# Group edges, opening, expert pick, biases on VectorE, second layer's first and last group, last stage's normalization and fillers, and one late clearing of semaphores

### What is the reference?

```python
mod = silu(c) @ wmod                       # shifts, scales, gates of each layer
h = layernorm(x) * (1 + ca) + sa
# layer 0: 32 query heads, 8 key/value heads, 32 latent heads, width 128
q, k, v = h@w_q, h@w_k, h@w_v;  lq = h@w_lq;  lk = lq@w_lk;  lv = h@w_lv
q, k, lk = rope(q), rope(k), rope(lk)
x = x + ga * (causal(q, k, v) @ w_o + causal(q, lk, lv) @ w_lo)
h = layernorm(x) * (1 + cb) + sb
scores = softmax([h, ratio] @ gate_w + gate_b)     # 3 experts, top 2
j = top_idx[:, 0, i]        # the first token's picks serve the whole batch element
x = x + gb * sum_i top_val_i * (act_j(h @ w1[j] + b1[j]) @ w2[j] + b2[j])
# layer 1: causal attention, 32 query heads, 8 key/value heads, no rope
x = x + ga * causal(h@w_q, h@w_k, h@w_v) @ w_o
x = x + gb * ((silu(h @ W_gate.T) * (h @ W_up.T)) @ W_down.T)
```

### What was edited?

1. **Opening.** The Silu is applied to the row c before TensorE spreads it over the partitions; the spread halves are copied between the square roots in `rows_scalar`. The order of the first low halves, modulations and projections is changed.
2. **First steps.** Three of the first latent values' tiles are projected at s = -1, in wide banks, and the fourth at s = 0. The low halves of the first five rope items are made by VectorE (`first_low`) and no longer by GpSimd. The table of Exp is loaded at s = -1 by a one-column operation. In steps 1 and 3 the last transposes stand behind the projections.
3. **Group edges.** ScalarE makes the high copy of k ahead of the swap, the scalings and the weight copies; GpSimd does the low halves of weights that are already there between those of q and k.
4. **End of the latent stage.** GpSimd gates `acc` at step 63; the four additions are spread over steps 64 and 65; the last head's first two products are done unit by unit. Fillers are 128x512 matmuls (`keep_loaded`).
5. **Expert pick.** First layers run in the order 0, 2, 1. Expert 1's activations are written into the slot of whichever expert was not picked, and TensorE computes 8 instead of 12 tiles of the second layer, with w2 addressed by a register that is loaded from memory. The biases are added by VectorE, which also gates the last four pieces of w2; the bias matmuls and the weights' transposes are gone.
6. **Last attention.** Other orders in the first, second and last two groups; the last normalization is done here, right behind the output, with 14 `keep_loaded`; `gated_mlp` starts with 3 of them.
7. **Semaphores.** "wide", "last" and "mlp" leave theirs to "all", so there is one clearing and barrier at the end instead of four.

The 12 bias matmuls have made room for two register loads, and register instructions stand between the matmuls. The core of the diff:

```diff
+    def __init__(self, nc, name, cleared_by=None):
         self.nc, self.name, self.ctx, self.sems = nc, name, ExitStack(), []
+        self.cleared_by = cleared_by or self
...
+        self.cleared_by.sems.append(self.nc.alloc_semaphore(name=f"{self.name}_{name}"))
+        return self.cleared_by.sems[-1]
...
+def keep_loaded(pe, bank, left, right, times):
+    for _ in range(times):
+        pe.matmul(bank, left, right, start=True, stop=True, skip_group_check=True)
...
+            found += [("lv", 0, t) for t in {-1: range(TB - 1), 0: range(TB - 1, TB)}.get(s, ())]
...
+    first_ropes = [("q", 0, 0), ("k", 0, 0), ("lk", 0, 0), ("q", 1, 0), ("lk", 1, 0)]
...
+                if s == U - 1:
+                    for t in range(TB):
+                        pool.wait_ge(bank_free, use["wo", (U - DIRECT) // K - 1, t])
+                        pool.tensor_tensor(acc[:, t], acc[:, t], gates[:, 0, 0], ALU.mult).then_inc(gated, 1)
...
+                turning = [item for item in turning if item not in first_ropes]
+                meanwhile = 0 if len(turning) > 1 else 1
                 for piece in found[:meanwhile]:
                     split_low(piece)
                 for item in turning[:1]:
                     rope_low(item)
+                if s > 0:
+                    for piece in found[meanwhile:]:
+                        split_low(piece)
                 for item in turning[1:]:
                     rope_low(item)
-                for piece in found[meanwhile:]:
-                    split_low(piece)
-            for t in range(TB):
-                pool.wait_ge(bank_free, use["wo", (U - DIRECT) // K - 1, t])
-                pool.tensor_tensor(acc[:, t], acc[:, t], gates[:, 0, 0], ALU.mult).then_inc(gated, 1)
+                if s <= 0:
+                    for piece in found[meanwhile:]:
+                        split_low(piece)
...
-            act.wait_ge(c_spread, 1)
-            act.activation(silu_c[:], ps_x[:], ACT.Silu).then_inc(silu_done, 1)
-            norm.rows_scalar(act)
+            act.wait_ge(c_in, 16)
+            act.activation(c_row, c_row, ACT.Silu).then_inc(row_silu, 1)
+            def spread_silu(t):
+                if t in (1, 2):
+                    act.wait_ge(c_spread, t)
+                    act.activation(silu_c[:, t - 1], ps_x[:, t - 1], ACT.Copy).then_inc(silu_done, 1)
...
                 pT_high(s - 1, 1)
                 pT_high(s - 1, 2)
+                if s > 0:
+                    for item in turning[1:]:
+                        high(item)
+                    turning = turning[:1]
...
+                if s == -1:
+                    act.activation(exp_seed[:], ident[:, 0:1], ACT.Exp)
...
+            def first_low(item):
+                n = rope_place[item]
+                hi, lo = target(item)
+                dve.wait_ge(rope_hi, n)
+                dve.tensor_tensor(lo, turned[:, n % 2], hi.bitcast(F32), ALU.subtract).then_inc(first_rope_lo, 1)
...
+                    if s in (U, U + 1):
+                        add_gathered(t)
...
-                if s == STEPS[-2]:
-                    for t in range(TB):
-                        add_gathered(t)
+                if s == U:
+                    add_gathered(1)
+                if s == U + 1:
+                    add_gathered(3)
...
+                if s == STEPS[-1]:
+                    for units in ((U - 2,), (U - 1,)):
+                        for h, t in found[:early]:
+                            out_product(h, t, units)
+                    found = found[early:]
+                    early = 0
...
+                filled = s in (1, 3)
                 transposes(s - 1, 1)
-                transposes(s - 1, 2)
+                if not filled:
+                    transposes(s - 1, 2)
...
+            next_norm.rows_tensor(pe, lambda t: keep_loaded(pe, ps_t[:, 0], oT.hi[:, last_unit % OS, 0:P],
+                                                            wo.hi[:, last_unit % WS, :], 4))
...
+    SEQUENCE = (0, 2, 1)
+    SLOTS = 2
...
+        w1, w2 = sc.split("w1", [P, 2, NC, D]), sc.split("w2", [P, E, FT, D])
...
+        gated_order = [n for n, (e, m, c) in enumerate(pieces) if m and e != 1]
+        vector_gated = [piece_n[1, 1, c] for c in range(NC)]
...
+                    if n == 3 * NC:
+                        sp.dma_start(b2[:], a["L0_ffn_b2"].partition_broadcast(P)).then_inc(b2_in, 16)
...
+                        if m == 2 * FT:
+                            act.wait_ge(slots_known, 1)
+                            slot = bass.ds(act.value_load(slots[0:1, 2:3], min_val=0, max_val=2), 1)
+                        to = aT.hi[:, place, f] if place < 2 else aT.hi[:, slot, f, :].rearrange("p a s -> p (a s)")
+                        act.activation(to, pre_bank(m), ACT.Copy).then_inc(a_hi, 1)
...
+                def gated_weights(n):
+                    dve.wait_ge(raw_in[n % RAW], 16 * (n // RAW + 1))
+                    dve.tensor_tensor(raw[:, n % RAW, :], raw[:, n % RAW, :], gate, ALU.mult).then_inc(w2_by_vector, 1)
...
+                gated_weights(vector_gated[1])
+                dve.wait_ge(slots_known, 1)
+                slot = bass.ds(dve.value_load(slots[0:1, 2:3], min_val=0, max_val=2), 1)
+                split_low(8, slot)
+                gated_weights(vector_gated[2])
+                split_low(9, slot)
+                gated_weights(vector_gated[3])
+                split_low(10, slot)
+                split_low(11, slot)
+                dve.wait_ge(b2_in, 16)
+                for e in range(E):
+                    dve.tensor_tensor(b2[:, e], b2[:, e], gate, ALU.mult).then_inc(b2_gated, 1)
...
+                def biases(t):
+                    for e in range(E):
+                        dve.wait_ge(b2_gated, e + 1)
+                        wait(dve, biased, E * t + e)
+                        dve.scalar_tensor_tensor(x[:, t], b2[:, e], weight[e][:, t:t + 1], x[:, t], ALU.mult,
+                                                 ALU.add).then_inc(biased, 1)
...
+                def out(i, t, expert, tiles):
...
+                        pe.wait_ge(a_lo, (E - 1) * FT + f + 1)
+                        w = [half.rearrange("p a d -> p (a d)") for half in w2[:, expert, f, :]]
+                        last = mm3(pe, ps_out[:, n % 3], aT[:, i, f, t * P:(t + 1) * P], w, f == 0, f == FT - 1)
+                    if tiles[-1] == FT - 1:
...
+                pre(2)
+                pe.wait_ge(slots_known, 1)
+                experts_of = [bass.ds(pe.value_load(slots[0:1, i:i + 1], min_val=i, max_val=i + 1), 1) for i in range(SLOTS)]
+                for tiles in (range(FT - 1), range(FT - 1, FT)):
+                    for t in range(3):
+                        out(0, t, experts_of[0], tiles)
+                out(0, 3, experts_of[0], range(FT))
                 for t in range(TB):
-                    last = pe.transpose(ps_misc[0:4, t * P:(t + 1) * P], weight[:, t, :], ident[:])
-                last.then_inc(turned_w, 1)
-                pre(2, range(1, FT))
-                biases()
-                for e in range(E):
-                    out(e)
-                next_norm.rows_tensor(pe)
+                    out(1, t, experts_of[1], range(FT))
+                next_norm.rows_tensor(pe, lambda t: keep_loaded(pe, ps_gate[:], aT.hi[:, 0, 0, 0:P], w2.hi[:, 0, 0, :],
+                                                                8 if t == TB - 2 else 0))
...
+    first_items = [("k", 0), ("vT", 0)]
+    order = first_items + [("q", 0), ("qT", 0), ("k", 1), ("v", 0)]
...
+                            act.wait_ge(w_in["g", 0], 16)
+                            for c in range(NC):
+                                act.activation(hT.hi[:, c], wide_weights["g", 0][:, c], ACT.Copy).then_inc(early_hi, 1)
...
                 dve.wait_ge(out_done, 1)
-                dve.tensor_tensor(x_own[:, 0], x_own[:, 0], gated, ALU.add).then_inc(out_done, 1)
+                dve.tensor_tensor(x_own[:, 0], ps_acc[:], x_own[:, 0], ALU.add).then_inc(out_done, 1)
+                next_norm.rows_vector(dve, lambda t: dve.wait_ge(out_done, 2))
...
+                        project(("k", 1), range(NC // 2))
+                        project(("qT", 0))
+                        project(("k", 1), range(NC // 2, NC))
                         project(("v", 0))
-                        project(("qT", 0))
...
+                        if g == GROUPS - 2:
+                            out_product(g - 1, 2)
+                            out_product(g - 1, 3)
+                        elif g >= 1:
+                            project(("vT", g + 1))
+                    scores(g + 1)
+                    if g == GROUPS - 2:
                         project(("vT", g + 1))
-                    scores(g + 1)
...
+                pe.wait_ge(early_hi, 1)
+                next_norm.rows_tensor(pe, lambda t: keep_loaded(pe, bank_of(("qT", GROUPS - 1)), hT.hi[:, 0, 0:P], hT.hi[:, 0, :], 14))
...
```

(5 more changed lines are left out.)

354 lines of the change are left out of this document (185 added, 169 removed).

### What does the profiler show before the change?

How to read it: one execution, slowest core, us unless ns; L and a number is a source line. 1 busy time by engine, 2 the same in 40 slices (tenths; PEclk the granted TensorE clock), 3 DMA queues, 4 the chain that set the end, 5 groups by cost and what they waited for, 6 DMA issues and landing times. The chain is left out here.

```text
span 1116.1 us, 17216 instructions; the slowest of 8 cores (1104.4 to 1116.1 us)
## 1 busy us (share of the span) xinstructions
PE 1051.5 (94%) x5318; PEld 889.1 (80%) x5318; DVE 662.6 (59%) x1660; ACT 737.5 (66%) x1680; POOL 647.8 (58%) x520
## 2 busy tenths in 40 slices
PE   6879999999999999999999999999899998999987
PEld 4668788788878878887887888788677877888876
DVE  5356657666765666675567566556665246554457
ACT  5588767766866876776587677757466146656464
POOL 3677647655674765567467556645358237756453
PEclk9899999999999999999999999999998777888887
DMA  8111313122131321313131111211142134554462
GB/s 246 44 42 59 104 44 90 58 91 85 44 104 43 109 72 57 95 35 117 31 109 49 51 52 49 76 30 38 38 120 85 57 83 131 148 150 122 114 189 97
DMA packets 77777, 93.67 MB, mean 84 GB/s; under 512 B 5908, under 2 KB 42644, under 8 KB 77688
## 3 DMA queue, kind: packets, MB, share of 16 engines
q1 hardware_dynamic: 77542, 92.51, 28.7%
q10 hardware_dynamic: 146, 0.07, 0.0%
HBM read 92.04 MB, written 0.26 MB: 83 GB/s over the span
## 5 line engine op out<-in xcount | busy, mean ns | idle before, releaser
L516 POOL TENSOR_TENSOR a_rope<-a_rope,a_sin 128x512 f32<-128x512 f32 x72 | 93.0, 1291 | 243.8 <-ACT a_rope L567 243.8
L586 ACT ACTIVATE a_prob<-a_prob,a_neg 128x384 f32<-128x384 f32 (+3 forms) x256 | 140.9, 553 | 29.6 <-DVE a_neg L750 28.7
L750 DVE CUSTOM_DVE_ANT_0 a_prob<-wide_ps_wide,a_mask 128x384 f32<-128x384 f32 (+3 forms) x256 | 115.6, 484 | 32.5 <-PE wide_ps_wide L66 26.0
L777 DVE TENSOR_TENSOR a_pT_lo<-a_ps_t,a_pT_hi 128x384 fp32r<-128x384 f32 (+1 forms) x192 | 110.9, 591 | 13.2 <-ACT a_pT_hi L595 11.3
L794 DVE SCALAR_TENSOR_TENSOR all_acc<-a_ps_x,a_inv,all_acc 128x512 f32<-128x512 f32 x116 | 86.8, 749 | 42.1 <-issue 40.4
L64 PE MATMUL a_ps_x<-a_wo_lo,a_oT_hi 128*128 128x512 f32 x256 | 109.0, 426 | 2.8 <-DVE all_x L794 2.1
L962 PE MATMUL a_ps_t<-all_ident,a_prob 128*128 128x128 f32 x640 | 93.3, 276 | 9.2 <-DVE a_pT_lo L777 6.1
L504 POOL TENSOR_TENSOR a_wo_lo<-wide_ring,a_wo_hi 128x512 fp32r<-128x512 f32 x65 | 84.2, 1296 | 29.9 <-ACT a_wo_hi L559 29.9
L66 PE MATMUL a_ps_x<-a_wo_hi,a_oT_hi 128*128 128x512 f32 x256 | 101.0, 394 | 0.0
L519 POOL TENSOR_TENSOR a_rope<-a_rope 128x512 f32<-128x512 f32 x72 | 94.5, 1313 | 11.0 <-POOL a_rope L516 0.9
L65 PE MATMUL a_ps_x<-a_wo_hi,a_oT_lo 128*128 128x512 f32 x256 | 100.8, 394 | 0.0
(11 more groups left out here) (396 smaller groups left out, 3177.0 us busy)
## 6 DMA issues: line engine op xcount, KB each, us to landing
wide_ring<-in_L_attn_w_q SPq DMA_DIRECT2D x64, 256.0 KB, 3.7
wide_ring<-in_L_attn_w_o SPq DMA_DIRECT2D x64, 256.0 KB, 2.7
all_x<-in_L_wmod SPq DMA_DIRECT2D x10, 1024.0 KB, 5.5
wide_ring<-in_L_attn_w_lv SPq DMA_DIRECT2D x32, 256.0 KB, 2.9
wide_ring<-in_L_attn_w_lo SPq DMA_DIRECT2D x32, 256.0 KB, 2.7
wide_ring<-in_L_ffn_w SPq DMA_DIRECT2D x24, 256.0 KB, 3.0
wide_ring<-in_L_attn_w_v SPq DMA_DIRECT2D x16, 256.0 KB, 3.3
wide_ring<-in_L_attn_w_k SPq DMA_DIRECT2D x16, 256.0 KB, 3.4
```

Of the source, the lines that this page charges most:

```text
L516: pool.tensor_tensor(swapped[:, n % 2], swapped[:, n % 2], k["sin"][:], ALU.mult).then_inc(sin_done, 1)
L586: act.activation(row, row, ACT.Exp, bias=neg[:, u % 2, i:i + 1], scale=-1.0, accum_out=total[:, u % 4, i:i + 1]).then_inc(exp_done, 1)
L750: dve.tensor_tensor_reduce(prob[:, u % 2, SCORE_AT[i]:SCORE_AT[i] + (i + 1) * P], ps_s[:, bank, at:at + (i + 1) * P], k["mask"][:, S - (i ...
L777: dve.tensor_tensor(pT.lo[:, part], ps_t[:, (3 * u + pc) % 2, 0:part.stop - part.start], pT.hi[:, part].bitcast(F32), ALU.subtract).then_i ...
```

### How long did it take before?

| | us |
|---|---|
| runs | 1117.57, 1201.57, 1108.95 (median 1117.57) |
| profiled execution, its own time | 1117.97 |
| its span on core 4, the slowest | 1116.1 |
| spans of the eight cores | 1108.8, 1107.6, 1115.3, 1115.3, 1116.1, 1115.1, 1104.4, 1108.7 |
| TensorE busy on core 4 | 1051.5 (94%) |
| VectorE, ScalarE, GpSimd busy | 662.6 (59%), 737.5 (66%), 647.8 (58%) |

### What did the forecast say?

TensorE was taken to bound the kernel, busy 1051.5 of core 4's 1116.1 us. Terms summing to 65.4 us took 1118.0 to 1052.6; with 2.4 for unplanned waits the forecast was 1055, range 1040 to 1074.

### Did it help?

Run time went down by 4.8%.

The changed kernel took 1064.5 us (median of 10 runs, 1062.4 to 1164.7) where the kernel before, timed beside it on the same chip, took 1127.5 us. The ratio is 0.952, with a 95% interval from 0.942 to 0.962: faster. The forecast was 1055 with a range from 1040 to 1074.

A forecast was written before the change was run, and what follows sets the result against it.

The forecast's parts named there:

- Edges: Group edges: waits for the keys' low half (17.1 us), four clock dips (6.8) and small waits (0.9) all go.
- Rival 1: Group edges: half of the waits and dips stay, 12 us, giving 1067 us; chance 0.13.
- Opening and first steps: Start of the kernel: shorter opening, waits and slow stretches go, sum 17.4 us, taken as 15, bounds 10 to 17.
- End of the latent stage: Four VectorE additions ahead of the last head's sums move into idle time: 3.2 us, bounds 2 and 4.
- Experts: Experts' stage: four tiles, bias matmuls and weight transposes go, 16.4 us, less 1.5 for register loads: 15, bounds 13 and 17.
- thin cover: Experts, VectorE: a tile's bias additions and output take 3.0 us, under TensorE's 3.15; at 3.4 TensorE would lose 1 us.
- nothing to hide behind: Experts: two register loads on TensorE's path cost 1.5 us, the pick being the last thing known.
- Rival 3: Experts: register instructions stall TensorE between second-layer matmuls, 14 us more, so the pick brings nothing: 1069 us; chance 0.04.
- Last attention: Last attention: faster opening fillers and no waits for qT (1.4) and probabilities (2.4): 5.5 us, bound 3.
- Rival 2: Last stages: core 4's clock returns to 1.00 for the last 90 us of dense matmuls, 1044 us; chance 0.07.
- Rival 4: Latent stage: denser work lowers the clock there already, 1118 us and over, or 1098; chance 0.08.
- Last stage and tail: Last stage: +1.3 to -2 us, taken as 0; tail: three of four clearings and barriers go, 1.9 us.

The follow-up runs named there:

- run 3: Changed kernel with the low halves of the first five rope items back on GpSimd; 1057.7 and 1063.6 us.
- run 4: Changed kernel with the experts' bias additions behind the first slot's outputs; no whole time given, the experts' stage takes 74.4 us on core 0.
- run 1: Kernel before with only the group edges changed, on ScalarE and GpSimd; 1095.9 us against 1118.1, without an interval.
- run 8: Changed kernel with four semaphore clearings and barriers at the end again; last matmul to end 6.41 us against 5.43, no whole time given.
- Run 9: Changed kernel with ScalarE's high copies of group 7's output weights late, each behind that group's transposed pieces; 1054.5 us against 1100.8, without an interval.
- run 7: Changed kernel with each 512-wide `keep_loaded` filler product replaced by two 128-wide transposes; 1070.7 us.
- runs 9 and 10: The second of these: changed kernel with GpSimd's last low halves of the second expert ahead of the third's gating; 1053.3 us against 1100.8, ratio 0.959.
- run 12: Changed kernel with late group 7 output-weight copies, second expert's low halves ahead of gating, and biases behind first slot's outputs; ratio 0.967 (0.962 to 0.973).

### Why the forecast held, and which steps of it missed

- **Edges (25 with dips and small waits).** Held: 22.7 us, and 23.7 by the edit alone. The copy's place gives 19.3, and no edge has a wait for the keys any more, so the slack that I worked out at the first one was enough at the others. Rival 1 (half of the waits stay) is out.
- **Opening and first steps (15).** Missed: 9.8 came. The scores of step 0 start 8.5 us earlier, but 2.8 of that is a product put off: the fourth latent tile's 12 matmuls, 0.23 us each, now stand behind them (138 matmuls from step 0 to step 4, and 126 before). So the opening, the wait for the latent values and the slow stretch gave some 5.7, for which the sum had 7.9. The step that failed is the waits of steps 0 to 4, 9.5 in the sum: from step 0 to step 4 it was 31.9 us and is 30.6, or 27.8 without the put-off product, so that 4.1 came. I let the waits for the transposes' low halves (6.1) vanish since their cause moved; instead 3.8 us of them stand in three places. VectorE's own rope halves aren't what came back (0.3 on balance, run 3). What keeps the 3.8 there no run shows. And one term was never in these steps: the 1.7 us for the scaled probabilities. That wait stands near the end of the latent stage, in step 62, and the change leaves it. The scores of step 2, for which I had said about 53 us, came at 56.6 on average. I had expected something to come back and priced it at 2.4; it was 7.6 (17.4 less 9.8). The wait in step 62, the kernel before, core 4, then the changed one, core 2:

```profile
773.48 0.66 PE L962 MATMUL a_ps_t<-all_ident,a_prob 128*128 128x128 f32 x4 [1.68 <-ACT a_prob L613]
...
742.71 0.66 PE L1025 MATMUL a_ps_t<-all_ident,a_prob 128*128 128x128 f32 x4 [1.65 <-ACT a_prob L636]
```

- **End of the latent stage (3.2).** Held: 2.7.
- **Experts (15).** Held at the lower clock: 15.5 us at 0.81, of which 0.8 is the next stage's fillers. At full clock it is about 10, since my price of 3.15 us for a tile is one of the lower clock. The "thin cover" on VectorE was the right worry with the wrong place: the tiles are 3.24 us apart at the start (837.45 to 840.69) against TensorE's 3.15, and what cost most at 0.81, 2.1 us, was the gating and the first bias additions at 1.6 to 1.8 us each. At full clock it was "the last expert's pieces end about when TensorE needs them": they come 3.3 us late. The register loads, 1.5 in the sum, were too dear, and "nothing to hide behind" failed: they stand between the first layer's last product and the second layer's first, and on core 2 of the changed kernel that gap is 0.61 us (825.85 to 826.46), which the profile puts down to `moe_w_lo`. By the Trainium skill's 600 ns at least for a tensor_load ("DMA: Bandwidth & Descriptors", section "Latency and other measured facts") two make 1.2; what they delayed TensorE by is half of that at most. For the register instructions between the matmuls and all else there run 4 leaves 1.2 us in four unnamed waits on core 0, none over 0.5. Rival 3 (14 us more for the register path) is out.
- **Last attention (5.5).** The table has 5.3 for it, and that is luck: the edits of this stage give nothing on balance. At 0.81 the way from its first product to its last output product takes 162.3 to 164.4 us with the stage of before (the kernel before and run 1) and 162.4 to 163.9 with the new one (run 8); near full clock 145.9 to 147.4 (run 1) and 146.8 to 150.4. What shortens the mean is that fewer cores are at 0.81, and for less long, which the forecast had as a rival and not in the sum. "I take all of it, since each queue's walk leaves TensorE covered" failed: the walk counted instructions at their usual length, and the stretch from group 6's scores to the end got 0.5 to 2.8 us longer at full clock (32.6 to between 33.1 and 35.4) and 4.1 on one core with a short fall of its clock. Run 9 gets it back to 32.75, so even then the new orders gain nothing there. The new order of the first group gains 2.0 us at 0.81 (15.9 to 13.9 from the first product to the first scores). The fillers went from 4.13 us to 2.82 at 0.81, 1.3 of the 1.75, but cores 1 and 7 of the kernel before had 2.82 already, and their kind doesn't matter (run 7); the means went from 3.5 to 2.7, and the table counts them in the row above.
- **The clock.** Rival 2, to which I gave 0.07, came half way. The slowest core has 1.00 from 952 to 1034 where the slowest core of before had 0.81: from group 1's to group 7's scores it is 7.2 us shorter, and no run ties that to an edit. Cores that are never long at 0.81 end at 1043.6 to 1047.6 us, close to this rival's 1044. Rival 4 (the denser latent stage brings the low clock early) is out: 99.76 of 100 us busy at 1.00. Of the Trainium skill's rule that I had weighed ("TensorE: Matmul & The Clock Gate", section "Seeing it yourself"), the runs show the level, 0.80 to 0.81. A whole die was at it in the changed kernel (cores 0 to 3), but not in general: in the kernel before, cores 2 to 5 are at 0.81 over 1000 to 1050 and the other four at 1.00, and in run 4 cores 4 and 5 are at 0.81 over 865 to 1020 and the other six at 0.98 to 1.00. Nor do they show that dense matmuls on all cores suffice, as the latent stage has them at 1.00.
- **Last stage and tail (0 and 1.9).** The stage gained 0.8, within its bounds. The tail gave 1.0, and the step that failed is the price of a clearing: three cost 0.33 us each (run 8). I had shared the 2.5 us behind the landing among four; what else is in it no run shows.

The sum was 8.9 us too high against the profiled run. 5.7 of it is in the cores' mean (65.4 against 59.7): 5.2 in the first steps, 2.1 at the edges, 0.9 in the tail, 0.7 in two others, less 2.5 that the experts' row and 0.8 that the last stage's gave beyond their terms. Some of the agreement is luck: the clock gave 2.0 of the experts' 17.5 and all of the last attention's 5.3, and no edit made these 7.3 us. The other 3.2 is that the slowest core now lies 8.0 us above the mean, and 4.7 before, as the low clock held one die here and not the other. The 2.4 us that I had set aside for unplanned waits covered a quarter of it.

### What carries over to other kernels?

At an edge where one engine releases three others, look for what is queued ahead of the releasing copy, not at the wait's own engine: one move on ScalarE gave 19 of 24 us. Where TensorE's wait has several chains that end close to each other, as in the experts here, reordering one of them gave nothing; the waits view shows only the last, and which one that is differs between 0.81 and 1.00, so compare it at the same clock. When work moves between GpSimd and VectorE, look at what each does at the same moment, since a queue's walk with usual durations misses what they cost each other.

### What did the runs show that I had not expected?

VectorE's operations whose wide operands all lie in SBUF (the core's main on-chip memory) wait for GpSimd. Alone against beside it: 0.17 against 4.45 us (128x2 scaling), 1.37 against 3.45 (four scalings of the probabilities), 0.75 against 1.77 and 1.58 (bias additions). Those that read one operand from PSUM keep their 0.56 to 0.69 us in the same microseconds, and so does the reciprocal of 128x2 (0.16), though its operands lie in SBUF. The Trainium skill ("SBUF — State Buffer", section "Who interferes with whom") says that VectorE and GpSimd share one pair of ports, which `tensor_scalar` in its two-port mode and operations with two SBUF inputs want, and of that mode that whoever issues first has the pair for the whole instruction while the other is blocked. This trace agrees as to which operations are held up. It differs in how long: from 987.41 to 991.83 GpSimd's instructions of 1.26 us (10.12 for eight) end three times before the last, and VectorE gets in only behind that. By the Trainium skill's rule it would have waited for one of them, 1.3 us at most.

The granted clock of the last stages followed no edit. In the profiled execution of the changed kernel it was 0.81 on cores 0 to 3 from 792 to 951 and 1.00 on cores 4 to 7 over the same time, but for short falls behind waits; in run 7 it was 0.79 to 0.80 on all cores from about 790 to 1000, in runs 9 and 10, on another chip, 0.88 to 0.94 during the experts and 0.92 or more after, and in run 12 0.97 or more throughout. The latent stage from 85 to 780 (to 745 in the changed kernel), busier than any of these, kept 1.00 in all of them. What starts the low stretch stays open.
